# Cross attention and feed forward: half of a feed forward product put before the last attention, two skip products split, loads and sums placed anew

**Profile.** How to read it: one execution, slowest core, us unless ns; L and a number is a source line. 1 busy time by engine, 2 the same in 40 slices (tenths; PEclk the granted TensorE clock), 3 DMA queues, 4 the chain that set the end, 5 groups by cost and what they waited for, 6 DMA issues and landing times.

```text
span 346.4 us, 3887 instructions; the slowest of 8 cores (338.4 to 346.4 us)
## 1 busy us (share of the span) xinstructions
PE 321.6 (93%) x1474; PEld 151.9 (44%) x1474; DVE 213.1 (62%) x368; ACT 137.3 (40%) x184; POOL 80.8 (23%) x73
## 2 busy tenths in 40 slices
PE   6989996999699999599999799989999999999995
PEld 3554342444244444244444574434444444444442
DVE  0488989789678899669452089845688074410101
ACT  1067984979737987712440062006200080000000
POOL 0032312142140822840007930110221001100000
PEclk9999998999899999899999899999999999999999
DMA  7990699606535499889890019200579000000000
GB/s 174 292 351 34 121 257 228 122 1 121 48 76 103 37 187 217 210 220 180 210 334 8 0 42 355 90 2 14 228 189 318 9 32 30 30 18 14 30 32 30
DMA packets 57747, 43.26 MB, mean 125 GB/s; under 512 B 51584, under 2 KB 51840, under 8 KB 54912
## 3 DMA queue, kind: packets, MB, share of 16 engines
q1 hardware_dynamic: 57584, 42.74, 47.5%
q10 hardware_dynamic: 144, 0.26, 0.3%
HBM read 26.21 MB, written 4.19 MB: 88 GB/s over the span
## 4 chain that ended last, share of the span: by engine, by line
PE 58%; DVE 20%; DMA 8%; issue 4%; SPq 3%; POOL 3%; ACT 3%; DVEq 0%; ACTq 0%; POOLq 0%
PE bank L1056 18%; PE bank L1057 17%; PE bank L1058 17%; DMA yn<-in_bias 4%; DVE rowmax L788 3%; PE bank L1065 2%; PE bank L1072 2%; DVE arena L842 2%; DVE arena L683 2%; SPq L279 2%; DMA yT_store<-in_wk 2%; POOL xb L599 1%; DVE xb L816 1%; DVE stats L823 1%; DVE xn L783 1%
## 5 line engine op out<-in xcount | busy, mean ns | idle before, releaser
L599 POOL TENSOR_TENSOR xb<-xb,yn 128x512 f32<-128x512 f32 x16 | 21.9, 1388 | 116.4 <-PE bank L1058 85.3
L1056 PE MATMUL bank<-arena,yT_store 128*128 128x512 f16 x128 | 48.5, 379 | 0.1
L1058 PE MATMUL bank<-arena,yT_store 128*128 128x512 f16 x128 | 48.5, 379 | 0.0
L1057 PE MATMUL bank<-arena,yT_store 128*128 128x512 f16 x128 | 48.5, 379 | 0.0
L1058 PE MATMUL bank<-w_split,yT_store 128*128 128x512 f16 x128 | 48.5, 379 | 0.0
L1057 PE MATMUL bank<-w_split,yT_store 128*128 128x512 f16 x128 | 48.5, 379 | 0.0
L1056 PE MATMUL bank<-w_split,yT_store 128*128 128x512 f16 x128 | 48.5, 379 | 0.0
L1056 PE MATMUL bank<-arena 128*128 128x512 f16 x96 | 36.4, 379 | 2.5 <-issue 1.4
L461 ACT ACTIVATE arena<-w_raw,scalars 128x2048 f16<-128x2048 f32 x8 | 15.5, 1992 | 54.7 <-DVE scalars L854 54.7
L1057 PE MATMUL bank<-arena 128*128 128x512 f16 x96 | 36.4, 379 | 0.0
L1058 PE MATMUL bank<-arena 128*128 128x512 f16 x96 | 36.4, 379 | 0.0
(11 more groups left out here) (157 smaller groups left out, 524.9 us busy)
## 6 DMA issues: line engine op xcount, KB each, us to landing
w_raw<-in_wT SPq DMA_DIRECT2D x16, 1024.0 KB, 6.9
out_x<-xb SPq DMA_DIRECT2D x16, 256.0 KB, 4.6
xb<-in_x SPq DMA_DIRECT2D x3, 1024.0 KB, 15.9
yT_store<-in_ctx SPq DMA_DIRECT2D x2, 512.0 KB, 8.1
arena<-in_lora_aT SPq DMA_DIRECT2D x1, 1024.0 KB, 6.8
arena<-in_lora_bT SPq DMA_DIRECT2D x1, 1024.0 KB, 6.0
yn<-in_bias SPq DMA_DIRECT2D x1, 1024.0 KB, 14.8
xb<-in_x SPq DMA_DIRECT2D x1, 512.0 KB, 14.4
```

Source lines behind the costliest of these rows:

```text
L599: pool.tensor_tensor(chunk, chunk, bias_sb[:, cols(q)], ALU.add).then_inc(biased, 1)
L1056: pe.matmul(dst, lhs[0], rhs[0], start=first, stop=False)
L1057: pe.matmul(dst, lhs[0], rhs[1], start=False, stop=False)
L1058: return pe.matmul(dst, lhs[1], rhs[0], start=False, stop=last)
```

**Timings so far.**

| what | before |
|---|---|
| time, median of 3 runs | 348.98 us (348.3 to 349.22) |
| time of the profiled execution | 348.32 us |
| its span, slowest core (7) | 346.4 us |
| spans of the 8 cores | 338.4 to 346.4 us |
| PE busy | 321.6 us, 93% |
| DVE busy | 213.1 us, 62% |
| ACT busy | 137.3 us, 40% |
| POOL busy | 80.8 us, 23% |
| chain that ended last | PE 58%, DVE 20%, DMA 8% |

**Computes.**

```python
# x: (16, 256, 2048), ctx: (16, 256, 512); W*: (256, 256); W: (2048, 2048); 8 LoRA pairs of rank 16
n = layernorm(x)
q = einsum('oc,bcn->bon', Wq, n)
k, v = einsum('oc,bcm->bom', Wk, ctx), einsum('oc,bcm->bom', Wv, ctx)
attention = softmax(einsum('bcn,bcm->bnm', q, k) / sqrt(256))
x = x + einsum('oc,bcn->bon', Wskip, n) + einsum('bnm,bcm->bcn', attention, v)
y = layernorm(x)
h = einsum('bsd,nrd->nbsr', y, lora_A)
lora = einsum('nbsr,nor->bso', h, lora_B * (2 * lora_weights)[:, None, None])
out = x + einsum('bsd,od->bso', y, W) + bias + lora
```

**Modification.** Half of `ffn(0, 0)` (chunks 0 to 7) is computed between the skip product and the attention of step 7. The second tile of the skip product of steps 2 and 4 comes behind the energies of the next step, and ScalarE's high part of the normalised columns of steps 4 and 6 is made behind the first two high parts of the probabilities. Step 3's turning of the row maxima comes behind its whole attention, and `diagonal` behind both additions. The loads of W's first block come one step later, two loads of the second block come ahead of the transposes of batch 1, GpSimd subtracts for LoRA ahead of the bias, and the sums for the scales of blocks 1 and 2 stand within a product.

```diff
+        SKIP_APART = (2, 4)
...
-                if s == 0:
+                if s == 1:
                     load_w(0, 1)
                     load_w(0, 2)
-                if s == 1:
+                if s == 2:
                     load_w(0, 3)
...
             sp.dma_start(b_raw, lora_bT).then_inc(b_in, 16)
+            for c in (1, 2):
+                sp.wait_ge(w_lo, c + 1)
+                load_w(1, c)
             rows_turned(1, 0)
             rows_turned(1, 1)
-            for c in range(1, WC):
-                sp.wait_ge(w_lo, c + 1)
-                load_w(1, c)
+            sp.wait_ge(w_lo, WC)
+            load_w(1, WC - 1)
...
                 probability_hi(s, 1)
+                behind()
                 probability_hi(s, 2)
...
-                if s + 2 < S:
+                if s + 2 < S and s not in SKIP_APART:
                     normalised_hi(s + 2)
+
+                def next_but_one():
+                    if s in SKIP_APART:
+                        normalised_hi(s + 2)
...
-                    exponentials(s + 1, rows)
+                    exponentials(s + 1, rows, next_but_one)
...
             inverse_deviation2(1)
+            difference(a_split[:, 1, :], a_raw, a_split[:, 0, :], a_hi, 1, a_lo)
+            difference(b_split[:, 1, :], b_raw, b_split[:, 0, :], b_hi, 1, b_lo)
             pool.wait_ge(yn_done, RT)
             pool.wait_ge(bias_in, 16)
             for rt in range(RT):
                 add_bias(0, rt)
-            difference(a_split[:, 1, :], a_raw, a_split[:, 0, :], a_hi, 1, a_lo)
-            difference(b_split[:, 1, :], b_raw, b_split[:, 0, :], b_hi, 1, b_lo)
...
-                if s == 3:
-                    dve.wait_ge(summed, 2)
-                    diagonal()
                 if s == 4:
...
                 attention_added(s, 1)
+                if s == 3:
+                    dve.wait_ge(summed, 2)
+                    diagonal()
...
-            def ffn(q, rt, between):
+            def ffn(q, rt, between, tiles=range(KT)):
...
-                for k in range(KT):
+                for k in tiles:
...
-                    if t == 0:
+                    if t == (s == 3):
                         reductions(s)
...
                 if s > 1:
-                    skip(s)
+                    skip(s, (0,) if s in SKIP_APART else (0, 1))
                 if s + 1 < S:
                     energies(s + 1)
+                if s in SKIP_APART:
+                    skip(s, (1,))
+                if s == S - 1:
+                    pe.wait_ge(exp_done, NT * S)
+                    ffn(0, 0, lambda k: None, range(KT // 2))
                 attention(s)
...
-            ffn(0, 0, lambda k: None)
+            ffn(0, 0, lambda k: None, range(KT // 2, KT))
             ffn(0, 1, lora_sum)
             ffn(0, 2, lambda k: None)
             pe.wait_ge(a_ready, 1)
-            ffn(0, 3, lambda k: None)
-            lora_down(0, lambda k: k != KT // 2 or weight_whole(1))
-            lora_down(1, lambda k: None)
+            ffn(0, 3, lambda k: k != 12 or weight_whole(1))
+            lora_down(0)
+            lora_down(1)
...
                 if k in (4, 12):
                     lora_up(k // 8, rt)
+                if rt == 2 and k == 8:
+                    weight_whole(2)
...
             for rt in range(RT):
-                if rt == 2:
-                    weight_whole(2)
                 ffn(1, rt, lambda k: both_up(rt, k))
```

More of the change, by code:

```diff
@@ L405, in probability_hi, with exponentials @@
                                scale=rinv[:, col(t)]).then_inc(prob_hi, 1)
-            def exponentials(s, between=None):
+            def exponentials(s, between, behind):
                 exponential(s, 0)
                 exponential(s, 1)
-                if between:
-                    between()
+                between()
                 exponential(s, 2)
@@ L1127, in energies, with lora_down @@
                     mm.then_inc(e_done, 1)
-            def lora_down(b, between):
+            def lora_down(b):
                 pe.wait_ge(a_lo, 1)
@@ L1134, in lora_down @@
                                       [yT[b][:, q, k, :] for q in range(2)], k == 0, k == KT - 1)
-                    between(k)
                 mm.then_inc(h_done, 1)
@@ L1159, in ffn @@
                     between(k)
-                mm.then_inc(ffn_done, 1)
+                if k == KT - 1:
+                    mm.then_inc(ffn_done, 1)
             pe.wait_ge(warm_ok, 1)
@@ L1183, in _, with skip @@
             pe.wait_ge(ident_ok, 1)
-            def skip(s):
+            def skip(s, tiles=(0, 1)):
                 b = s // STEPS
@@ L1193, in skip @@
                     pe.wait_ge(x1_done, CT * (s - 1))
-                for t in range(CT):
+                for t in tiles:
                     if s == 2 and t:
@@ L1204, in skip @@
                                           [xn[:, s % 2, q, k, :] for q in range(2)], k == 0, False)
-                mm.then_inc(skip_done, 1)
+                if t == CT - 1:
+                    mm.then_inc(skip_done, 1)
             def attention(s):
```

**Predicted.** The prediction took TensorE to set the end, its few waits and the slow clock behind them being the loss. Gains of 6, 4, 3 and 1.5 us made 14.5, less 3 at the LoRA maxima: 11.5 net, 337.5 us, range 333 to 343.

**Outcome.** The kernel now needs 2.7% less time.

The changed kernel takes 340.17 us (median of four executions: 338.52, 339.24, 341.10 and 360.59 us) where the kernel before took 349.1 us beside it. In some executions, here that of 360.59 us, some cores ran at a mean granted clock of about 0.9 or less; ratios leave these out, and of the kernel with two edits together, which has no others, only the cores at 0.98 or more are read. The ratio is 0.9733, interval 0.9682 to 0.9784, so 9.3 us less.

A forecast was written before the change was run, and what follows sets the result against it.

The forecast's parts named there:

- Half a tile into step 7's wait, about 6 us: Before step 7's attention: half a feed forward tile covers TensorE's 4.4 us wait and its slow clock, about 6 us gained.
- About 3 us back at the LoRA maxima: Second feed forward tile: TensorE reaches the small LoRA sum earlier; a new 2 us wait, 3 us with slow clock.
- strongest way to a slower kernel: Two loads of W hold batch 1's transposes up 12 us or more, third tile waits: 351 us; chance of slower 0.03.
- Step 3's wait, about 4 us: Step 3: TensorE's 3.0 us wait for the row maximum goes almost wholly, about 4 us gained with the slow clock.
- the wait ahead of step 1's attention: Before step 1's attention: TensorE's 3.0 us wait should shrink, but nothing was counted, as VectorE is busy without a gap.
- GpSimd's order, 3 us: Before the LoRA product: subtracting ahead of the bias removes TensorE's 2.3 us wait, 3 us with some slow clock.
- The sum for block 2's scale placed within a product of block 1, 1.5 us: Block 1: placing the sum within a product removes TensorE's 1.5 us wait.

**Why the prediction was right in its time and wrong in one step.**

The forecast was 337.5 us with a range of 333 to 343; measured were 340.2 us, against 349.1 before.

**The main cause.** The gain arises behind the skip product of step 7 and nowhere ahead of it: from the first energies to that skip the kernel took 108.29 us before and 108.31 after, in the mean of eight cores; from there to the last matmul 6.8 us less. Two edits by themselves make 5.7 us, and they need each other. On the kernel before, the half feed forward tile in step 7 by itself changed nothing (348.93 us, ratio 0.9977 with an interval that holds 1). GpSimd's LoRA subtraction ahead of the bias by itself gave 3.1 us. With both, the stretch from step 7's skip to block 1 took 62.1 us instead of 67.8, where the half alone left 67.9 and GpSimd's order alone 65.9. Behind its additions of a late bias (the load landed at 184.0 us on core 0 with the half alone) the subtraction held the LoRA product at a time that did not move with TensorE, and a TensorE that came earlier just waited 5.2 us there. The rest is block 1, 2.0 us less, less 0.8 us that a lowered clock behind the LoRA maxima took back. The changed kernel without the half took 342.47 us, 2.5 us more by the ratios, with intervals that just overlap.

**Half a tile into step 7's wait, about 6 us: right.** From step 7's skip to the second feed forward tile 18.13 us instead of 24.34, which is 6.2 us.

**About 3 us back at the LoRA maxima: right in size.** The second tile took 13.30 us instead of 10.50. VectorE of core 3 after, with its two LoRA maxima as one row and then the maximum that TensorE waits for:

```profile
160.30 4.47 DVE L664 TENSOR_REDUCE scalars<-arena 128x1 f32<-128x2048 f32 x2
164.81 0.21 DVE L883 TENSOR_SCALAR scalars<-scalars 128x1 f32<-128x1 f32 x1
165.06 0.15 DVE L664 TENSOR_REDUCE scalars<-scalars 128x1 f32<-128x1 f32 x1
```

TensorE waited 1.8 us for it, and its small sum ran at 165.26. But the maxima were not the only hold. With the sum moved into the next tile that wait was gone and core 0 waited 3.0 us for the rows of the third tile, whose transposes stand behind two loads of W; the time stayed at 340.9 and 341.7 us. The prediction's strongest way to a slower kernel was that these loads hold the transposes up by 12 us or more. In the four kernels with the loads ahead the transposes took 12.4 to 18.8 us to issue, and 10.7 to 10.9 in those without: a hold of 2 to 8 us, which in the changed kernel no core waited for.

**Step 3's wait, about 4 us: the step that failed.** The prediction put it that this wait "goes almost wholly" and added its 4 us to the sum. The wait did go, from 3.0 to 0.2 us on the slowest cores, and the stretch from step 3's attention to step 4's took 3.0 us less in the mean. But 4 us more were spent from step 2's attention to step 3's (16.93 instead of 12.95 us; on core 3, 1.7 of it at a lowered clock behind a wait of 2.4 us for step 2's transposes, and the rest at a wait of 2.1 us for the low part that GpSimd makes), and steps 4 to 6 took 2.0 more, while 2.9 us were gained from the first energies to step 2's attention. The sum is zero, and VectorE's rows show where the time went. From the first energies to step 7's first maximum of the energies, in the mean of eight cores, it waited 1.6 us for TensorE instead of 4.4, but the same instructions kept it busy for 89.4 us instead of 86.7, and it got there only 0.5 us earlier. On core 7 normalising two tiles for step 6, for one, took 2.56 us instead of 0.99; the instructions there that grew most all ran beside a subtraction of GpSimd's. This is read from the traces; no run moves GpSimd's subtractions alone. With all edits of steps 1 to 6 undone the kernel took 341.85 us, 2.0 us more by the ratios with intervals that overlap, and 109.14 us from the first energies to step 7's skip instead of 108.31; kernels with the same order of these steps differ by as much. The prediction saw that VectorE ran without a gap from step 1 to step 3 and struck the wait ahead of step 1's attention for that reason; it did not ask the same of step 3.

**GpSimd's order, 3 us: right for the slowest core, by a narrow reading.** On core 7 the stretch from the third tile to block 1 fell from 35.5 to 32.3 us. Four cores of eight had next to no such wait before and gained nothing. The prediction read only the slowest core's waits, which suits a time that the slowest core sets. It also took this as an independent term, and so did not see that without it the half is worth nothing.

**The sum for block 2's scale placed within a product of block 1, 1.5 us: right.** Block 1 took 46.76 us instead of 48.72, 2.0 us; it took 46.76 in all four kernels with the sum there and 48.47 or more in all that have it between two tiles.

Without step 3's 4 us the forecast would have been 341.5 us. No run assigns the 1.3 us from there to the 340.2 measured to an edit; that they made the miss of 4 us look smaller is luck.

**What to carry to other kernels.**

A wait taken from one engine is a gain only if the engine it waited for can also go on earlier: look at that engine's idle time over the whole stretch before counting the wait, and at what its instructions will then run beside. Work moved into a gap only pays if what follows does not stand behind something with a time of its own, here a subtraction queued behind a late load; look one stage further for the next holder before adding gains up. With several cores, compare stages on all of them, since the page before and the page after can come from different cores.

**What the runs showed that was not expected.**

The same wait cost differently. All cores of the changed kernel waited 1.8 or 1.9 us for the LoRA maxima. Behind the wait core 0 ran at a granted clock of 0.50 and core 1 at full clock, and their second tiles took 14.2 and 12.7 us. Core 0 after, stretches (us, busy time of each engine, clock, DMA share, GB/s):

```profile
164.00:166.00 2.00, 2.00 (x6) 0.76 (x5) 1.83 (x7) 0.00 (x0) 0.00 (x0) 0.50 0.97 186
166.00:168.00 2.00, 2.00 (x8) 0.74 (x7) 1.90 (x5) 1.71 (x1) 0.00 (x0) 0.80 1.03 198
```

Core 1 after, whose small sum ran at 161.2 us where core 0's ran at 162.8:

```profile
162.00:164.00 2.00, 2.00 (x10) 0.80 (x9) 1.86 (x5) 0.00 (x0) 0.00 (x0) 1.00 1.02 188
```

0.50 is the lower of the two levels, 1.2 GHz; six matmuls were counted in two microseconds there, and ten at full clock. What decides between the two is not shown.

VectorE's normalising of two tiles took 2.56 us when it ran beside a subtraction of GpSimd's, and 0.99 us when that subtraction had run earlier. GpSimd, core 7 before and after, the same subtraction:

```profile
93.85 2.27 POOL L605 TENSOR_TENSOR arena<-yT_store,arena 128x512 f16<-128x512 f32 x2 [6.97 <-ACT arena L383]
```

```profile
96.98 2.45 POOL L614 TENSOR_TENSOR arena<-yT_store,arena 128x512 f16<-128x512 f32 x2 [7.16 <-ACT arena L387]
```

Before it fell into VectorE's wait for TensorE (93.85 to 96.1 us); after, it runs from 96.98 to 99.4 us beside the normalising (97.15 to 99.7 us). So the 2.73 us that VectorE no longer waited were in part filled by this. The Trainium skill, "SBUF — State Buffer", section "Who interferes with whom", says that only the port pair which VectorE and GpSimd share causes contention, and that it is an exclusive lock. By that rule the lock would explain the rows here, which agree with it: 2.56 us on one engine against 2.45 on the other. No run here changes one of the two alone.
